# Summing sorted edge chunks in PSUM banks picked by registers, with one-hots made eight at a time

## The chip, the cores and the metric

The kernel runs on one core of a Trainium2 chip. The metric is the device time of one execution in microseconds, the median of several runs.

## The reference

A chain of four graph layers over 1250 nodes with 512 features and one list of 40000 edges (`src`, `dst`, a type and a weight). Each layer adds a graph part and an attention part to x, then a part with 8 experts. What matters here are the three sums over edges:

```python
# L0: mean over neighbours, three layers
deg = jnp.maximum(segment_sum(ones_like(dst), dst, num_segments=n), 1.0)[:, None]
h_neigh = segment_sum(h[src], dst, num_segments=n) / deg
rst = relu(h @ W_self[l] + h_neigh @ W_neigh[l] + b[l])
# L1: sum over neighbours
agg = segment_sum(h[send], rec, num_segments=h.shape[0])
# L3: sum over neighbours, weighted
m = feature[src] * edge_w
agg = segment_sum(m, dst, num_segments=feature.shape[0])
```

Both sums are products with a dense matrix of 1250 x 1250: `adj[s, d]` counts the edges from s to d, and the weight matrix holds the sum of their weights. L2 is different: it gathers rows by edge and uses one count for each pair of type and target.

## The kernel before

Nodes lie in 10 tiles of 125 (`TP`, `NT`). The pair of a source tile and a target tile is a bucket (`NB` = 100), numbered source tile first. The kernel builds both dense matrices on the chip. Edges lie as 125 partitions x 320 columns (`EC`).

**Keys and ranks** (lines 1046 to 1226): every edge gets a place in an order sorted by bucket, where each bucket begins a new chunk of 128 places (`NCH` = 412 chunks). `lane` is the place in the chunk, `chunk` the chunk's number, `bucket_of` the bucket of each chunk. VectorE, TensorE and GpSimd work in steps of 8 columns. The counts for L2 go out to `count_table`, x goes out to `x_table`, and SyncE waits for both (1227, 1228) ahead of the gate.

A gate is a meeting of all engines: each drains and waits until the others have arrived; `pool=True` includes GpSimd.

**Sort** (1244 to 1289): for each of the 320 columns VectorE compares an iota with `lane` (one-hot of 128) and with `chunk` (one-hot of 412) and makes two more one-hots scaled by the node numbers within their tiles; ScalarE makes two scaled by the high and low half of the weight; TensorE multiplies the four with the chunk one-hot and adds up in banks 0 to 3. Four sets of buffers. The sums are copied to `slots`: for each place the edge's s, d, weight high and weight low. Ahead of this GpSimd clears `sums` (1238), 25000 floats in each partition, and then scatters the edge records to `edge_table` with 320 indirect DMAs (`scatter_edges`, 770).

**Bucket products** (1291 to 1334): for each of the 412 chunks VectorE makes the one-hots of s and d (1301, 1302), ScalarE multiplies that of d by both halves of the weight (1321, 1322), TensorE makes two products into bank n mod 8 (1332, 1334), and VectorE reads the bucket's number into a register (1310) and adds the bank to that bucket's part of `sums` (1315).

**Conversion** (1337 to 1371): for each of 10 row blocks ScalarE and VectorE round the counts to `adj` and split the weights into two halves of 16 bits, and SyncE stores these to `weight_table` through two buffers. L3 loads them much later.

**Degrees** (1384 to 1428): x is loaded back, weights are loaded; 30 products of a block of ones with `adj` give the degrees, VectorE takes the maximum and the reciprocal; `transposes` (428 to 451) makes `xT` and splits xn into the halves `xs`. Then L0's three layers run: `aggregate` (1413), products with W (328), norm.

After them the edge records are read back (1473) and GpSimd gathers the count of each edge with 352 indirect DMAs (949), beside the L0 experts and what follows. L2 makes rows for all types (`expert_products` with `stage_rows`, 2019 to 2024) and sums them by edge (`messages`); that needs the gathered counts.

## Time and profile before

| | us |
|---|---|
| median of 3 runs | 4819.52 (4818.35 to 4826.03) |
| the profiled execution | 4814.74 |
| its span, first to last instruction | 4813.0 |
| TensorE busy | 3544.0 (74%) |
| VectorE busy | 2377.1 (49%) |
| ScalarE busy | 1500.5 (31%) |
| GpSimd busy | 1376.1 (29%) |

The rows use short names: PE is TensorE's products and PEld its weight loads, DVE is VectorE, ACT ScalarE, POOL GpSimd, SP SyncE; a q behind a name is that engine's sequencer, which handles registers and semaphores and issues DMAs. L1315 is line 1315. "out<-in" are the tiles written and read. Durations of neighbouring instructions of one engine overlap, so what an instruction costs in a stream is the distance of two starts.

### The profile page before, as it was taken

The numbers are of one execution on the slowest core, as the hardware profiler recorded it, in microseconds if no ns is written. First come the engines' busy times: TensorE is split into PE (matmuls) and PEld (weight loads), VectorE is DVE, ScalarE is ACT, GpSimd is POOL, SyncE is SP. The second block draws the span as 40 slices with busy tenths as digits, with TensorE's granted clock in tenths as the row PEclk, the third lists the DMA queues.
The fourth block names the chain that finished last, engine by engine and source line by source line (L and its number), as shares of the span: only waits on it lengthen the run. The fifth ranks groups of instructions, "written<-read, shape, count | busy, mean of one in ns | idle before, by whom it ended". The sixth has DMA issues, their size and how long they took to land.

```text
span 4813.0 us, 52234 instructions
## 1 busy us (share of the span) xinstructions
PE 3544.0 (74%) x16380; PEld 2016.6 (42%) x16380; DVE 2377.1 (49%) x5444; ACT 1500.5 (31%) x3184; POOL 1376.1 (29%) x1339
## 2 busy tenths in 40 slices
PE   2766896662888459787897987776873778768994
PEld 1443333331444336455554652222451346435662
DVE  5399998884333563533454103333247121345664
ACT  2202777773111100132232220000511142316773
POOL 1088777700000477740000007775001000010002
PEclk9856995555989679898798999999886888878997
DMA  1000000002000000100001346765103100016664
GB/s 67 20 7 2 4 4 4 4 1 88 21 18 18 30 10 26 36 27 18 27 17 44 125 136 199 202 201 148 35 9 110 39 22 14 1 37 216 223 221 151
DMA packets 171594, 311.10 MB, mean 65 GB/s; under 512 B 37194, under 2 KB 57662, under 8 KB 171024
## 3 DMA queue, kind: packets, MB, share of 16 engines
q1 hardware_dynamic: 97760, 174.99, 10.6%
q0 software_dynamic: 58624, 104.44, 8.6%
q10 hardware_dynamic: 15024, 29.40, 1.7%
q8 instruction: 92, 1.51, 0.1%
q14 instruction: 94, 0.77, 0.1%
HBM read 259.70 MB, written 48.64 MB: 64 GB/s over the span
## 4 chain that ended last, share of the span: by engine, by line
PE 51%; DVE 23%; POOL 6%; issue 5%; DMA 5%; ACT 4%; DVEq 2%; SPq 2%; ACTq 0%; POOLq 0%; PEldq 0%; PEld 0%
PE ps L328 25%; PE ps L337 9%; PE ps L1413 4%; PE ps L2502 4%; DVE lane_field L1257 3%; DVE sums L1315 3%; PE ps L2008 2%; POOL gathered L1956 2%; DMA gathered<-rel_table,index_stage 2%; POOL pair_hot L1160 2%; DVE chunk_hot L1255 2%; DVE lane_hot L1253 2%; DVE chunk_hots L1301 1%; PE ps L2225 1%; DVE stats L550 1%
## 5 line engine op out<-in xcount | busy, mean ns | idle before, releaser
L328 PE MATMUL ps<-weights_split,xT 128*125 128x512 f16 (+1 forms) x3240 | 701.1, 378 | 14.8 <-DVEq L267 11.4
L1956 POOL DMA_INDIRECT gathered<-rel_table,index_stage x352 | 353.6, 1005 | 864.6 <-DVE index_stage L1965 769.6
L328 PEld LDWEIGHTS ps<-weights_split,xT 128*125 128x125 f16 x3240 | 439.2, 139 | 264.3 <-issue 35.2
L2008 PE MATMUL ps<-gathered,weighted_hot 128*125 128x512 f32 x704 | 345.3, 639 | 143.9 <-DMA gathered<-rel_table,index_stage 130.9
L770 POOL DMA_INDIRECT edge_table<-record_stage,slot_stage x320 | 384.3, 1201 | 121.9 <-issue 86.4
L949 POOL DMA_INDIRECT count_stage<-count_table,row_stage x352 | 359.4, 1021 | 134.3 <-issue 99.3
L1279 PE MATMUL ps<-chunk_hot,lane_field 125*128 125x412 f16 x1280 | 264.4, 342 | 58.0 <-DVE lane_field L1257 52.9
L1332 PE MATMUL ps<-chunk_hots 128*125 128x250 f16 x412 | 193.0, 468 | 147.0 <-ACT chunk_hots L1322 143.8
L2008 PEld LDWEIGHTS ps<-gathered,weighted_hot 128*125 128x125 f32 x704 | 134.3, 200 | 354.6 <-issue 287.4
L148 DVE TENSOR_TENSOR weights_split<-weights_in,weights_split 128x2048 f16<-128x2048 f32 (+1 forms) x55 | 123.1, 2249 | 296.0 <-ACT weights_split L135 296.0
L337 PE MATMUL ps<-xT,weights_split 128*128 128x417 f16 (+1 forms) x1296 | 240.4, 348 | 26.9 <-DVEq L267 12.5
L1267 ACT ACTIVATE lane_field<-lane_hot,w_high 125x128 f16<-125x128 f16 x320 | 128.5, 402 | 322.0 <-DVE lane_hot L1253 318.9
L2527 DVE TENSOR_TENSOR weights_split<-weights_in,weights_split 128x2048 f16<-128x2048 f32 x68 | 155.9, 2292 | 106.6 <-ACT weights_split L2522 106.6
L526 ACT ACTIVATE rstd<-rstd 125x10 f32<-125x10 f32 x10 | 2.1, 212 | 654.0 <-DVE rstd L555 654.0
L1315 DVE TENSOR_TENSOR sums<-ps,sums 125x250 f32 x412 | 172.4, 418 | 67.1 <-issue 44.6
L1981 DVE TENSOR_TENSOR x<-ps,x 125x512 f32 x88 | 60.8, 691 | 287.8 <-PE ps L2008 287.8
L2410 POOL DMA_INDIRECT rel_table<-xn,place x20 | 23.8, 1191 | 618.2 <-SPq L267 612.4
L1321 ACT ACTIVATE chunk_hots<-chunk_hots,slots 128x125 f16<-128x125 f16 x412 | 165.2, 401 | 101.5 <-DVE chunk_hots L1302 100.3
L337 PE MATMUL ps<-group_xT,weights_split 128*128 128x256 f16 x1632 | 184.6, 275 | 13.4 <-ACT group_hT L2535 7.4
L135 ACT ACTIVATE weights_split<-weights_in 128x2048 f16<-128x2048 f32 (+1 forms) x55 | 102.4, 1872 | 295.3 <-DVEq L1621 150.9
L1279 PEld LDWEIGHTS ps<-chunk_hot,lane_field 125*128 125x128 f16 x1280 | 101.5, 98 | 220.9 <-DVE lane_field L1257 167.0
L518 PE MATMUL ps<-ident,xn 125*128 125x125 f32 x360 | 81.7, 396 | 151.7 <-DVE xn L571 125.7
(506 smaller groups left out, 6745.7 us busy)
## 6 DMA issues: line engine op xcount, KB each, us to landing
weights_in<-in_L_ffn_we SPq DMA_DIRECT2D x68, 1024.0 KB, 5.7
rel_table<-rel_out ACTq DMA_DIRECT2D x80, 250.0 KB
weights_in<-in_L_ffn_W SPq DMA_DIRECT2D x18, 512.0 KB, 4.6
group_rows<-rel_table SPq DMA_DIRECT2D x17, 512.0 KB, 6.2
pick_table<-group_out ACTq DMA_DIRECT2D x17, 512.0 KB, 5.1
weights_in<-in_L_ffn_experts SPq DMA_DIRECT2D x8, 1024.0 KB, 5.5
weights_in<-in_L_gnn_W_rel SPq DMA_DIRECT2D x8, 1024.0 KB, 6.7
weights_in<-in_L_ffn_tv_W SPq DMA_DIRECT2D x16, 512.0 KB, 4.9
```

Of the source, the lines that this page charges most:

```text
L328: last = pe.matmul(dst, srcT[:, a, k, tile_of(t)], w[:, b, k, :], start=start, stop=stop and k == k_blocks - 1 and a == 1)
L337: last = pe.matmul(dst, w[:, a, k, f * 128:(f + 1) * 128], srcT[:, b, k, lo:lo + n], start=k == 0 and a + b == 0, stop=k == k_blocks - 1 a ...
L770: pool.indirect_dma_start(edge_table, bass.IndirectOffsetOnAxis(ap=slot_stage[:, b, j:j + 1], axis=0), record_stage[:, b, j, :], None).the ...
L949: pool.indirect_dma_start(count_stage[:, b, j:j + 1], None, count_table, bass.IndirectOffsetOnAxis(ap=row_stage[:, b, j:j + 1], axis=0)).t ...
L1279: last = pe.matmul(ps[:, f, 0:NCH], lane_field[:, b, f], chunk_hot[:, b], start=n == 0, stop=n == EC - 1)
L1315: dve.tensor_tensor(a, ps[0:TP, n % 8, 0:2 * TP], a, ALU.add).then_inc(added, 1)
L1321: act.activation(hot[:, n % 4, 2], hot[:, n % 4, 1], ACT.Copy, scale=slots[:, 2, n:n + 1])
L1332: pe.matmul(ps[0:TP, n % 8, 0:2 * TP], h[:, 0], h[:, 1:3].rearrange("p a n -> p (a n)"), start=True, stop=False)
L1413: last = pe.matmul(ps[:, b, 0:n], xs[:, part, t, f * 128:(f + 1) * 128], adj[:, t, lo:lo + n], start=t + part == 0, stop=t == NT - 1 and p ...
L1956: pool.indirect_dma_start(got[:, s, j, :], None, table, bass.IndirectOffsetOnAxis(ap=index[:, s, j:j + 1], axis=0)).then_inc(rows_in[s], 16)
L2008: last = pe.matmul(bank(s), hot[:, s, j, :], got[:, s, j, :], start=j == 0, stop=j == GJ - 1)
L2502: last = pe.matmul(bank(4 + t, 128), hT[:, pa, KD * h + k, t * 128:(t + 1) * 128], wd[:, pb, k, :], start=h == 0 and k + pa + pb == 0, sto ...
```

## The change

Sort: eight columns are one step. Two sets of buffers, each for eight columns. The one-hot of the lane is made once for eight columns; the two scaled by node numbers are products with it (two tensor-tensor instructions of 8 x 128). The chunk one-hots remain eight instructions, now 416 wide, as `NCH` is rounded to a multiple of 8. GpSimd splits xn into `xs` beside this. The slots stay in PSUM, banks 0 to 3, apart from the low half of the weight, which is copied for GpSimd.

Bucket products: the one-hots of 8 chunks come from one comparison on VectorE (s and d, 2000 elements) and two products (weight high on VectorE, weight low on GpSimd, 1000 elements each). There is one product on TensorE for each chunk, 375 columns wide (count, weight high, weight low). It adds to one of banks 4 to 7, picked by the bucket's number, which TensorE reads into registers four at a time. ScalarE follows bucket by bucket: when the bucket's last chunk is done, it copies the bank to `adj` and to a row buffer, and clears the bank. A full row block goes out to `weight_sums` as it is. `sums`, its memset and the conversion stage are gone.

Moved: `split_weights` makes the two halves of the weights on GpSimd beside L2's relation products, between two new gates. The scatter starts behind the bucket products. The gather and the reading back of the records come behind the L0 experts. x and xT keep their place in memory, so x is not stored and loaded again and the transposes after the degrees go; the degree sums use banks 4 to 6 and have no gate behind them. SyncE's waits for `count_table` and x go as well.

```diff
-NCH += -NCH % 4
+NCH += -NCH % 8
...
+        def split_weights(c):
+            parts = sbuf(c, "weight_parts", [TP, 2, 2, N])
+            half = sbuf(c, "weight_half", [TP, 2, 2, N], F16)
...
+            @block.gpsimd
+            def _(pool):
+                def fetch(i):
+                    pool.dma_start(parts[:, i % 2], weight_sums[:, tile_of(i), :].rearrange("a p n -> p a n")
+                                   ).then_inc(parts_in[i % 2], 16)
+                fetch(0)
+                for i in range(NT):
+                    b = i % 2
+                    link = chain(pool, split_chain, 3 * i)
+                    if i + 1 < NT:
+                        fetch(i + 1)
+                    pool.wait_ge(parts_in[b], 16 * (i // 2 + 1))
+                    link(pool.tensor_tensor(parts[:, b, 0], parts[:, b, 0], parts[:, b, 1], ALU.add))
+                    if i >= 2:
+                        pool.wait_ge(half_out[b], 16 * (i // 2))
+                    link(pool.tensor_copy(half[:, b, 0], parts[:, b, 0]))
+                    link(pool.tensor_tensor(half[:, b, 1], parts[:, b, 0], half[:, b, 0], ALU.subtract))
+                    pool.dma_start(weight_table[:, tile_of(i), :].rearrange("a p n -> p a n"), half[:, b]).then_inc(half_out[b], 16)
+                for b in range(2):
+                    pool.wait_ge(half_out[b], 16 * (NT // 2))
...
+                    dve.tensor_scalar(bucket_from_1[:], ps[0:1, 5, 0:NCH], float(NB - 1), 1.0, ALU.min, ALU.add)
+                    dve.tensor_scalar(bucket_end[:], last_chunk[0:1, :], 1.0, None, ALU.add)
...
-                        sp.wait_ge(counts_stored, 16)
-                        sp.wait_ge(x_stored, 16)
...
-            pool.memset(sums[:], 0.0).then_inc(sums_blank, 1)
-        scatter_edges(0, EC // SC)(block)
...
-                        bucket = dve.value_load(bucket_of[0:1, n:n + 1], min_val=0, max_val=NB - 1)
-                        dve.wait_ge(built, n + 1)
-                        if n:
-                            dve.wait_ge(added, n)
-                        a = sums[:, bass.ds(bucket, 1), :].rearrange("p o w -> p (o w)")
-                        dve.tensor_tensor(a, ps[0:TP, n % 8, 0:2 * TP], a, ALU.add).then_inc(added, 1)
...
-                        pe.matmul(ps[0:TP, n % 8, 0:2 * TP], h[:, 0], h[:, 1:3].rearrange("p a n -> p (a n)"),
-                                  start=True, stop=False)
-                        pe.matmul(ps[0:TP, n % 8, TP:2 * TP], h[:, 0], h[:, 3], start=False, stop=True).then_inc(built, 1)
...
+                    for i in range(STEPS):
+                        b = i % 2
+                        if i >= 2:
+                            dve.wait_ge(sorted_upto, Q * (i - 1))
+                        dve.tensor_tensor(lane_hot[:, b], iota_ch[0:TP, 0:128].rearrange("p (o n) -> p o n", o=1)
+                                          .to_broadcast([TP, Q, 128]),
+                                          lane[:, Q * i:Q * (i + 1)].rearrange("p (q o) -> p q o", o=1)
+                                          .to_broadcast([TP, Q, 128]), ALU.is_equal).then_inc(lane_ready, 1)
+                        for q in range(Q):
+                            dve.tensor_scalar(chunk_hot[:, b, q], iota_ch[0:TP, :], chunk[:, Q * i + q:Q * i + q + 1], None,
+                                              ALU.is_equal)
+                        dve.wait_ge(lane_ready, i + 1)
+                        for f, one in ((0, s_one), (1, d_one)):
+                            dve.tensor_tensor(lane_field[:, b, f], lane_hot[:, b],
+                                              of_step(one, i).to_broadcast([TP, Q, 128]), ALU.mult).then_inc(ends_ready, 1)
...
+                    for i in range(STEPS):
+                        act.wait_ge(lane_ready, i + 1)
+                        for q in range(Q):
+                            for f, w in ((2, w_high), (3, w_low)):
+                                last = act.activation(lane_field[:, i % 2, f, q], lane_hot[:, i % 2, q], ACT.Copy,
+                                                      scale=of_step(w, i)[:, q])
+                            last.then_inc(weights_ready, 1)
+                @block.gpsimd
+                def _(pool):
+                    for t in range(NT):
+                        pool.tensor_copy(xs[:, 0, t, :], xn[:, t, :]).then_inc(tokens_high, 1)
+                        pool.wait_ge(tokens_high, t + 1)
+                        pool.tensor_tensor(xs[:, 1, t, :], xn[:, t, :], xs[:, 0, t, :], ALU.subtract)
+                @block.tensor
+                def _(pe):
+                    for i in range(STEPS):
+                        b = i % 2
+                        pe.wait_ge(ends_ready, 2 * i + 2)
+                        for q in range(Q):
+                            pe.wait_ge(weights_ready, Q * i + q + 1)
+                            for f in range(4):
+                                last = pe.matmul(ps[:, f, 0:NCH], lane_field[:, b, f, q], chunk_hot[:, b, q],
+                                                 start=i + q == 0, stop=i == STEPS - 1 and q == Q - 1)
+                            last.then_inc(sorted_upto, 1)
...
+        CB, BANKS = 8, 4
+        with ExitStack() as c:
+            hot = sbuf(c, "chunk_hots", [128, 2, CB, 4, TP], F16)
+            sums = sbuf(c, "weight_rows", [TP, 2, 2, N])
...
+                def spread(v, n):
+                    return v.rearrange("p f (n o) -> p n f o", o=1).to_broadcast([128, CB, n, TP])
+                @block.vector
+                def _(dve):
+                    dve.memset(half_one[:], 1.0)
+                    dve.memset(hot[:], 0.0).then_inc(hots_blank, 1)
+                    for k in range(NCH // CB):
+                        b, g = k % 2, slice(CB * k, CB * (k + 1))
+                        dve.wait_ge(built, max(CB * (k - 1), 0) + 1)
+                        dve.tensor_tensor(
+                            hot[:, b, :, 0:2, :], iota_one.rearrange("p (o u n) -> p o u n", o=1, u=1)
+                            .to_broadcast([128, CB, 2, TP]), spread(ps[:, 0:2, g], 2), ALU.is_equal).then_inc(ends_hot, 1)
+                        dve.wait_ge(ends_hot, k + 1)
+                        dve.tensor_tensor(hot[:, b, :, 2:3, :], hot[:, b, :, 1:2, :], spread(ps[:, 2:3, g], 1),
+                                          ALU.mult).then_inc(highs_hot, 1)
+                @block.gpsimd
+                def _(pool):
+                    pool.wait_ge(low_slot_in, 1)
+                    for k in range(NCH // CB):
+                        b, g = k % 2, slice(CB * k, CB * (k + 1))
+                        pool.wait_ge(ends_hot, k + 1)
+                        pool.tensor_tensor(hot[:, b, :, 3, :], hot[:, b, :, 1, :],
+                                           low_slot[:, g].rearrange("p (n o) -> p n o", o=1).to_broadcast([128, CB, TP]),
+                                           ALU.mult).then_inc(lows_hot, 1)
+                @block.tensor
+                def _(pe):
+                    pe.wait_ge(hots_blank, 1)
+                    for k in range(BANKS):
+                        last = pe.matmul(ps[0:TP, 4 + k, 0:3 * TP], hot[:, 0, 0, 0], hot[:, 0, 1, 0:3].rearrange("p f n -> p (f n)"),
+                                         start=True, stop=True)
+                    last.then_inc(built, 1)
+                    at_least_1 = pe.alloc_register("at_least_1")
+                    for n in range(NCH):
+                        h = hot[:, n // CB % 2, n % CB]
+                        if n % 4 == 0:
+                            _, buckets = nc.values_load_multi_w_load_instructions(
+                                bucket_from_1[0:1, n:n + 4], engines=[mybir.EngineType.PE], min_val=1, max_val=NB,
+                                skip_runtime_bounds_check_because="counted on chip and clipped to the number of buckets")
+                        if n % CB == 0:
+                            pe.wait_ge(highs_hot, n // CB + 1)
+                            pe.wait_ge(lows_hot, n // CB + 1)
+                        pe.reg_alu(at_least_1, buckets[n % 4], 1, ALU.max)
+                        pe.wait_ge(cleared, at_least_1)
+                        pe.matmul(ps[0:TP, bass.ds(buckets[n % 4] % BANKS + 4, 1), 0:3 * TP].rearrange("p o n -> p (o n)"),
+                                  h[:, 0], h[:, 1:4].rearrange("p a n -> p (a n)"), start=False, stop=True,
+                                  skip_group_check=True).then_inc(built, 1)
+                @block.scalar
+                def _(act):
+                    act.activation(low_slot[:], ps[:, 3, 0:NCH], ACT.Copy).then_inc(low_slot_in, 1)
+                    act.sem_inc(cleared, BANKS)
+                    for q in range(NB):
+                        i, cols = q // NT, slice(TP * (q % NT), TP * (q % NT + 1))
+                        if q % NT == 0 and i >= 2:
+                            act.wait_ge(sums_out[i % 2], 16 * (i // 2))
+                        if q < NB - 1:
+                            act.wait_ge(built, act.value_load(bucket_end[0:1, q:q + 1], min_val=1, max_val=NCH + 1))
+                        else:
+                            act.wait_ge(built, NCH + 1)
+                        v = ps[0:TP, 4 + (q + 1) % BANKS, 0:3 * TP].rearrange("p (f n) -> p f n", f=3)
+                        act.activation(adj[:, i, cols], v[:, 0, :], ACT.Copy)
+                        act.activation(sums[:, i % 2, :, cols], v[:, 1:3, :], ACT.Copy).then_inc(row_ready, 1)
+                        act.wait_ge(row_ready, q + 1)
+                        act.activation(v, ones[0:TP, 0:TP].rearrange("p (o n) -> p o n", o=1).to_broadcast([TP, 3, TP]),
+                                       ACT.Copy, scale=0.0).then_inc(cleared, 1)
...
+                        sp.wait_ge(row_ready, NT * (i + 1))
+                        sp.dma_start(weight_sums[:, tile_of(i), :].rearrange("a p n -> p a n"), sums[:, i % 2]
+                                     ).then_inc(sums_out[i % 2], 16)
...
+        scatter_edges(0, EC // SC)(block)
...
+            @block.tensor
+            def _(pe):
+                for b, (lo, n) in enumerate(CHUNKS):
+                    for t in range(NT):
+                        last = pe.matmul(ps[:, 4 + b, 0:n], half_one[:], adj[:, t, lo:lo + n], start=t == 0, stop=t == NT - 1)
+                    last.then_inc(degree_sums, 1)
+            @block.vector
+            def _(dve):
+                for b, (lo, n) in enumerate(CHUNKS):
+                    dve.wait_ge(degree_sums, b + 1)
+                    dve.tensor_scalar(degree_all[:, lo:lo + n], ps[:, 4 + b, 0:n], 1.0, None, ALU.max
+                                      ).then_inc(degree_chain, 1)
+                    dve.wait_ge(degree_chain, 2 * b + 1)
+                    dve.reciprocal(degree_all[:, lo:lo + n], degree_all[:, lo:lo + n]).then_inc(degree_chain, 1)
+                dve.wait_ge(degree_chain, 6)
...
-            transposes(xn, xT, KD, tokens=xs)
...
-            gather_counts(0, NC // SC)(block)
...
+            gather_counts(0, NC // SC)(block)
...
+            gate(pool=True)
+            split_weights(c)
...
+            gate(pool=True)
         messages(rel_table, F_RELSRC, x, None, "L2")
```

## Rows read from the trace of the kernel before

**Rows 1.** The page, its first line.
```profile
span 4813.0 us, 52234 instructions
```
**Rows 2.** Windows by stage: the second line names the columns.
```profile
core 0: us, PE busy (x) PEld busy (x) DVE busy (x) ACT busy (x) POOL busy (x), PEclk, DMA share, GB/s
...
437.00:731.00 294.00, 264.38 (x1280) 101.51 (x1280) 292.90 (x1280) 221.91 (x640) 225.27 (x226) 0.99 0.08 4
731.00:1117.00 386.00, 236.41 (x824) 118.29 (x824) 318.12 (x1238) 281.48 (x826) 174.43 (x176) 0.51 0.05 3
1117.00:1174.00 57.00, 0.00 (x0) 0.00 (x0) 17.86 (x15) 17.67 (x15) 0.00 (x0) 0.50 0.30 110
...
2655.00:2868.00 213.00, 207.41 (x960) 130.96 (x960) 16.04 (x7) 60.42 (x87) 0.00 (x0) 0.99 0.36 121
```
**Rows 3.** Timeline ahead of the sort: start, duration, engine, line, what; idle time before.
```profile
416.13 20.94 POOL L1238 MEMSET sums<- 125x25000 f32 x1 [10.68 <-SPq L267]
416.15 20.97 DVE L1253 TENSOR_SCALAR lane_hot<-iota_ch,lane 125x128 f16<-125x128 f16 x1 [5.26 <-SPq L267]
```
**Rows 4.** Timeline in the sort, VectorE and TensorE.
```profile
479.02 3.14 PE L1279 MATMUL ps<-chunk_hot,lane_field 125*128 125x412 f16 x16 [0.26 <-DVE lane_field L1257]
...
727.16 0.24 DVE L1253 TENSOR_SCALAR lane_hot<-iota_ch,lane 125x128 f16<-125x128 f16 x1
727.33 0.32 DVE L1255 TENSOR_SCALAR chunk_hot<-iota_ch,chunk 125x412 f16<-125x412 f16 x1
727.56 0.30 DVE L1257 TENSOR_SCALAR lane_field<-iota_ch,lane,s_one 125x128 f16<-125x128 f16 x1
727.79 0.58 DVE L1257 TENSOR_SCALAR lane_field<-iota_ch,lane,d_one 125x128 f16<-125x128 f16 x1
728.01 0.40 DVE L1253 TENSOR_SCALAR lane_hot<-iota_ch,lane 125x128 f16<-125x128 f16 x1
```
**Rows 5.** Groups of instructions, 218 to 416 us: count, busy us, mean ns, idle before.
```profile
L1173 DVE TENSOR_TENSOR dst_hot<-iota_ch,d_one 125x1000 f16<-125x1000 f16 x40 | 59.1, 1479 | 3.5 <-ACTq L267 0.4
...
L1070 DVE TENSOR_TENSOR d_tiles<-iota_tile,tile_f 125x3200 f16<-125x3200 f32 x1 | 3.5, 3484 | 0.0
```
**Rows 6.** Lines 1310 and 1315 (ns min/median/max), and the last additions in the timeline.
```profile
L1310 DVEq TENSOR_LOAD <-bucket_of x412: 297/299/562, 732.7 to 1115.1; - x138
L1310 DVEq FUSED_REGOPS  x412: 190/190/216, 733.3 to 1115.4; - x138
...
L1315 DVEq FUSED_REGOPS  x412: 57/57/71, 734.1 to 1115.8; - x138
...
1113.38 0.42 DVE L1315 TENSOR_TENSOR sums<-ps,sums 125x250 f32 x1 [0.52 <-PE ps L1334]
1114.21 0.42 DVE L1315 TENSOR_TENSOR sums<-ps,sums 125x250 f32 x1 [0.41 <-DVE sums L1315]
```
**Rows 7.** Two lines of GpSimd's elementwise work: ns min/median/max, first and last start.
```profile
L1163 POOL TENSOR_TENSOR kind_hot<-d_tiles,types x40: 1257/1260/2220, 259.4 to 404.2; 125x640 f16<-125x640 f16 x40
...
L2172 POOL TENSOR_TENSOR x<-x,lnb_all x10: 1262/1711/1738, 3674.3 to 3688.0; 125x512 f32<-125x512 f32 x10
```
**Rows 8.** Timeline from the conversion to the first aggregate product.
```profile
1119.30 46.91 SPq L1369 DMA_DIRECT2D weight_table<-weights_half  x10
1174.25 7.79 PE L1402 MATMUL ps<-adj,half_one 125*128 125x417 f16 x30 [60.04 <-DVE half_one L1390]
1174.58 0.15 PEld L1402 LDWEIGHTS ps<-adj,half_one 125*128 125x128 f16 x1 [0.20 <-issue]
1174.92 0.15 PEld L1402 LDWEIGHTS ps<-adj,half_one 125*128 125x128 f16 x1 [0.20 <-issue]
...
1222.42 0.88 PE L1413 MATMUL ps<-adj,xs 125*128 125x417 f16 x2 [3.91 <-ACTq L267]
```
**Rows 9.** The indirect DMAs of scatter and gather: count, ns, first and last start.
```profile
L770 POOL DMA_INDIRECT edge_table<-record_stage,slot_stage x320: 1182/1187/1426, 438.5 to 957.6; - x160
...
L949 POOL DMA_INDIRECT count_stage<-count_table,row_stage x352: 940/944/3288, 1605.1 to 2112.2; - x176
```

211 lines of the change are left out of this document (50 added, 161 removed).

## The prediction

> **What bounds the kernel now.** I read the page for the span first [rows 1]; the profiled execution took 4814.7 us around a span of 4813.0, and the median of the runs shown is 4819.5, so a difference worked out in the span is taken over to the median unchanged. Then I cut the stretch that the change touches into windows [rows 2]: sorting 437 to 731, bucket products 731 to 1117, conversion 1117 to 1174, degrees and transposes 1174 to 1222 [rows 8]. In the first, VectorE is busy 292.9 of 294 us and is the bound. In the second no engine is full (VectorE 318, ScalarE 281, TensorE 236 at the granted clock 0.51, that is the lower level, 1.2 GHz): a chain binds. In the third all engines are idle two thirds of the time. The chain and the timeline say the rest: ahead of the sort VectorE waits 5.26 us for SyncE and then 20.97 us behind GpSimd's memset [rows 3]; a sort step of 0.84 to 0.92 us is four VectorE instructions started 0.17, 0.23, 0.23, 0.22 us apart [rows 4], while TensorE's four products need about 0.71.
>
> **Sort.** Removed: the wait for two DMAs (5.26 becomes a gate's 0.6, -4.7 us) and the memset (-21.0) [rows 3], whose place in memory isn't needed any more. The slots stay in PSUM, which drops their copy. Per batch of 8 columns VectorE then has 8 comparisons of the 416-wide kind at 0.235 [rows 4] and three tensor-tensor products of 1024 elements. Their nearest row is 3200 elements in 3.484 us, 1.09 ns each [rows 5], so 1.1 us: 8 x 0.235 + 3 x 1.1 = 5.2 us. A dearer row is the 1000-element one with GpSimd working beside it, 1.48 us [rows 5, 7]; with it a batch is 6.3 us. I take 5.2, because GpSimd is idle after the first few batches here: the scatter is moved out. TensorE has 32 products of 416 columns: 0.173 each at 2.4 GHz, and at most 0.196, from 16 in 3.14 us with some waiting in it [rows 4]. I take 0.177, near the clock's price: 5.66 us. ScalarE's 16 activations at 0.3 are 4.8. So TensorE becomes the bound, barely: 40 x 5.66 = 226. Added: VectorE's first batch 5.2, the start at the lower clock 2.5, a gate 1, and the splitting of xn on GpSimd, 10 copies and 10 subtractions of 512 elements, some 20 us at 1.26 to 1.71 us for a subtraction [rows 7]. The two engines do shut each other out: the memset held VectorE for its whole length [rows 3]. Between 0 and 20 us, I take 8, since two engines alternate and TensorE has work queued. Sum 243, against 295.4 (437.1 to 732.5): -52.
>
> The Trainium skill (SBUF — State Buffer, "Who interferes with whom") says that a VectorE instruction with two SBUF inputs contends with a GpSimd instruction that reads SBUF, and one with a single SBUF input outside the two-port modes does not. The 1.48 against 1.1 us of rows 5 agrees; by this rule the bucket stage below, whose VectorE inputs are one from SBUF and one from PSUM, is free of it, and the sum stays.
>
> **Bucket products.** Before, 412 chunks take 384 us, 0.93 each, on a chain of two one-hots, an addition of 0.42 and a register load [rows 6]. Now a batch of 8 chunks passes: VectorE ends, 2000 elements, 2.2 us; then GpSimd lows, 1000 elements, at 1.97 ns (640 in 1.26) 2.0 us [rows 7], beside VectorE's highs 1.1; then 8 products on TensorE; and only then may VectorE write that buffer again. There are two buffers, so the period is half of this loop. The product itself is 375 columns, 0.31 us at the lower level (417 columns every 0.34) [rows 8], and its clock will stay low. The sequencer is the unknown: the trace has no TensorE instruction addressed by a register. VectorE's register load is 0.299, its arithmetic 0.190, the address arithmetic 0.057, and where nothing else stands between, load to use to next load repeats every 0.83 us [rows 6], so some 0.05 lies between any two. A product now has a maximum, a wait, address arithmetic, a weight load and the product: 0.35 to 0.50, I take 0.42; and every fourth a load of four registers, 0.35 if like the single one, 1.2 if it costs four. Eight: 8 x 0.42 + 2 x 0.35 = 4.1, of which one load hides in a wait. Loop: (2.2 + 2.0 + 3.8 + 0.5 for four hand-overs) / 2 = 4.25; the sequencer alone is 4.1. I take 4.3 us per batch. Cheapest: 0.31 per product, 3.6 per batch; dearest: four full loads and 0.5 per product, 6.4.
>
> ScalarE per bucket: copies of 125 and 250 elements and a clear of 375. Its 826 activations of about 125 elements were busy 281 us, 0.34 each [rows 2]; I estimate 0.34, 0.45 and 0.55, and 1.5 us with a wait between; 100 buckets are 150 us, in the shade of 224, and four banks even out the short buckets. With 52 batches: memset of the one-hots, 8000 elements at the 0.84 ns of rows 3, 6.7; blank products 1.6; first batch 8.2; 51 x 4.3 = 219.3; last bucket 1.5; last row's DMA 8, for twice the bytes of a 5.2 us one (ten in 52 us) [rows 8]; a gate 1. Sum 246 where 441.7 (732.5 to 1174.2) were: -195. This contains the whole conversion stage, whose 53 us are paced by its DMAs; its rows now leave beside the products.
>
> **Degrees and transposes.** Before, from the first degree product (1174.25) to the first aggregate product (1222.42) 48.2 us go by, of which 7.8 are the 30 products [rows 8]; reciprocal, transposes, splitting of xn and weights follow. Now x, xT and xs are in place, the degree sums lie in banks 4 to 6, and TensorE goes straight on: 9 us, -39. If VectorE's reciprocals came late, four banks would cover about 15 us. Cover gone: at most 10 us.
>
> **What is moved.** Scatter (519 us from 438.5) and count gather (508 us from 1605.1) are GpSimd's alone [rows 9]. The scatter now starts at the degrees and has the three layers, the expert routing and the experts, about 730 us, to run in. The stage that reads its records back is moved with the gather and costs the same at its new place. The gather starts behind the L0 experts and must end before the new gate ahead of the relation products, 690 us on. Both fit. VectorE beside such DMA issues ran 0.918 per step against 0.84 to 0.86 [rows 4]; it is busy only a third of the layers, so 0 to 8 us, I take 2. The split of the weights: per row block two additions or subtractions of 1250 elements at 2.5 to 3.3 ns and a copy, 7 to 12 us, and two DMA starts of 1.2 to 3: 97 to 186 us in all, beside 213 us of relation products on TensorE [rows 2, 7]. Hidden; two gates, 2 us. Together +4.
>
> **Sum.** -25.7 - 52 - 195 - 39 + 4 = -308: 4819.5 becomes 4511.
>
> **Rivals.** (1) The load of four registers costs four loads. TensorE's sequencer is then the bound: 8 x 0.42 + 2 x 1.2 = 5.8 us a batch, 52 x 1.5 = +78; with 0.5 a product 6.4, +109: 4589 to 4620. For it speaks that VectorE's single load has no part that looks shared; against it, that one instruction may fetch neighbours at once. In the Trainium skill (Runtime: NRT & Kernel Launch, "Instruction fetch mechanics") a load is about 200 ns per register even in bulk; by that, as an estimate, four are 0.8 us and the batch 5.0, +36, so 4547; the 0.299 us for one register in rows 6 neither confirms nor excludes it. (2) TensorE's register work hides under the 0.31 us product: 3.6 a batch, -36, and the sort at 5.5, -6: 4469. (3) VectorE keeps the sort at 6.3 a batch, as in its dear row: +26 and 8 for collisions: 4545. (4) GpSimd's moved work spills over a gate: the split at 186 us plus landings, or the gather, +30 to +50: 4550. (5) Slower than before: each register-addressed product waits out the one before, because it can't be prepared ahead: 0.83 us of load-to-use as in rows 6 plus 0.47 of a finished product, 1.3 us, 10.4 a batch, 52 x 6.1 = +317: 4828. It decides from 1.2 us a product. Against it: VectorE's loads ran during its additions. (6) The change doesn't do what it says, since banks picked by registers need a free bank each: if ScalarE's clear were late at each short bucket, 80 of them at 0.5 us, +40; four banks speak against it.
>
> **How the numbers follow.** Forecast 0.50 (own range 4475 to 4550), rival 1 0.21, rival 2 0.14, rivals 3, 4 and 6 together 0.12, rival 5 0.02, anything else 0.01. The likeliest gives 4511. The range takes in rival 2 and nearly all of rival 1: 4460 to 4625. Faster by over 0.2% (9.6 us, about what a measurement can tell): 0.97; within it 0.01; slower 0.02.
>
> **What would show it.** Sort: a batch of 5.7 us, TensorE's releaser seldom VectorE, granted clock 1.0. Buckets: a batch of 4.3 us at clock 0.5, TensorE waiting for GpSimd or VectorE in each; if it only waits for "issue" and the batch is near 6, rival 1. First aggregate product about 9 us after the first degree product. No engine waiting for GpSimd at the gates around the relation products. Wrong would make it above all the cost of a register on TensorE, then a clear that can't keep up.

## The result, and the profile after

| | before | after |
|---|---|---|
| median, us | 4819.1 | 4540.2 (4536.1 to 4545.1, 4 runs) |
| ratio, 95% interval | | 0.942 (0.940 to 0.944) |
| profiled execution, us | 4814.7 | 4542.9 |
| its span, us | 4813.0 | 4541.2 |

The change takes 279 us away, where 308 were forecast. The spans differ by 271.8, and by stage (boundaries are first starts of the lines named in [rows 2, 3, 8, 9] and of those that answer to them; the sort before counts from 437.1, where VectorE goes on behind the memset, since its two instructions that had begun at 416 were held until then) they do so like this:

| stretch | before | after | difference | forecast |
|---|---|---|---|---|
| up to the sort's first instruction | 437.1 | 412.4 | -24.7 | -25.7 |
| sort | 295.4 | 243.9 | -51.5 | -52 |
| bucket products (and conversion) to the first degree product | 441.7 | 235.3 | -206.4 | -195 |
| degrees to the first aggregate product | 48.2 | 7.75 | -40.4 | -39 |
| from there to the first relation product | 1432.8 | 1434.7 | +1.8 | +2 |
| first relation product to the first gathered product of L2 | 228.0 | 271.0 | +43.0 | +2 |
| from there to the end | 1929.8 | 1936.2 | +6.4 | 0 |

All parts that the change was made of came out within 1 us of the forecast or better. What is missing sits in one stage that the change doesn't compute: the relation products.

The page of the changed kernel: span, and two groups (count and shape | busy us, mean ns | idle before and what ended it).
```profile
span 4541.2 us, 47770 instructions
...
L329 PE MATMUL ps<-weights_split,xT 128*125 128x512 f16 (+1 forms) x3240 | 713.6, 382 | 45.2 <-ACT rel_out L2051 29.9
...
L1380 PE MATMUL ps<-chunk_hots 128*125 128x375 f16 x416 | 155.0, 531 | 57.7 <-POOL chunk_hots L1357 30.0
```
Before, the first group (then L328) had 701.1 us busy and 14.8 idle. Now there are 30 us of waiting for ScalarE's copy of a relation row, and 12.5 us more of busy time for the same 3240 products, since the clock fell behind the pauses (granted 0.85 between 2362 and 2390 us). The waits of that stretch, 2320 to 2600 us (us in total, times, longest), and three rows of its timeline:
```profile
ACT rel_out L2051 <- DMA rel_table<-rel_out: 150.7, 59, 8.3
...
POOL weight_parts L956 <- DMA weight_parts<-weight_sums: 74.8, 6, 17.3
...
ACT rel_out L2051 <- PE ps L329: 35.2, 19, 2.0
...
PE ps L329 <- ACT rel_out L2051: 29.9, 14, 5.4
```
```profile
2407.47 0.27 ACTq L2055 DMA_DIRECT2D rel_table<-rel_out  x1
2414.21 0.60 ACT L2051 ACTIVATE rel_out<-ps 125x512 f32<-125x512 f32 x1 [6.91 <-DMA rel_table<-rel_out]
...
2414.86 4.49 PE L329 MATMUL ps<-weights_split,xT 128*125 128x512 f16 x12 [4.51 <-ACT rel_out L2051]
```
ScalarE can't copy a row out of its bank, because the store that last used the row buffer isn't done; so the bank isn't free, and TensorE stands. Before, ScalarE waited for no store here, only for TensorE:
```profile
ACT rel_out L2019 <- PE ps L328: 144.0, 74, 2.1
```
The window after the change, with granted clock, share and rate of the DMA engines at the end, against 0.99, 0.36 and 121 in [rows 2], and against 0.96, 0.39 and 133 over the whole 228.0 us that the stage took before:
```profile
2334.00:2605.00 271.00, 219.88 (x960) 133.90 (x960) 22.42 (x19) 60.62 (x87) 91.67 (x56) 0.92 0.55 182
```

The sort, VectorE's first step and a later one (start, duration; compare [rows 4]):
```profile
412.40 1.23 DVE L1283 TENSOR_TENSOR lane_hot<-iota_ch,lane 125x1024 f16<-125x1024 f16 x1 [1.46 <-SPq L268]
413.54 4.83 DVE L1288 TENSOR_SCALAR chunk_hot<-iota_ch,chunk 125x416 f16<-125x416 f16 x8
418.30 2.17 DVE L1292 TENSOR_TENSOR lane_field<-lane_hot,s_one 125x1024 f16<-125x1024 f16 x1
...
503.64 1.23 DVE L1283 TENSOR_TENSOR lane_hot<-iota_ch,lane 125x1024 f16<-125x1024 f16 x1 [0.27 <-PE ps L1320]
504.78 1.98 DVE L1288 TENSOR_SCALAR chunk_hot<-iota_ch,chunk 125x416 f16<-125x416 f16 x8
506.69 1.22 DVE L1292 TENSOR_TENSOR lane_field<-lane_hot,s_one 125x1024 f16<-125x1024 f16 x1
...
509.27 1.23 DVE L1283 TENSOR_TENSOR lane_hot<-iota_ch,lane 125x1024 f16<-125x1024 f16 x1 [0.23 <-PE ps L1320]
```
A later step lasts 5.63 us (503.64 to 509.27), and VectorE waits a quarter of a microsecond for TensorE in it. In the first one the same eight comparisons take 4.83 instead of 1.98: GpSimd is splitting xn until 438.

The bucket stage: its prologue, a steady batch, and TensorE's load of four registers (count, ns min/median/max).
```profile
658.17 6.72 DVE L1340 MEMSET chunk_hots<- 128x8000 f16 x1 [1.61 <-issue]
...
666.50 2.24 DVE L1344 TENSOR_TENSOR chunk_hots<-iota_ch,ps 128x2000 f16<-128x2000 f16 x1 [1.61 <-PE ps L1365]
...
791.94 2.24 DVE L1344 TENSOR_TENSOR chunk_hots<-iota_ch,ps 128x2000 f16<-128x2000 f16 x1 [0.32 <-PE ps L1380]
...
792.70 2.99 PE L1380 MATMUL ps<-chunk_hots 128*125 128x375 f16 x8 [0.80 <-ACT ps L1400]
...
795.73 2.24 DVE L1344 TENSOR_TENSOR chunk_hots<-iota_ch,ps 128x2000 f16<-128x2000 f16 x1 [0.32 <-PE ps L1380]
...
796.49 0.97 PEld L1380 LDWEIGHTS ps<-chunk_hots 128*125 128x125 f16 x4 [1.32 <-issue]
796.50 2.95 PE L1380 MATMUL ps<-chunk_hots 128*125 128x375 f16 x8 [0.81 <-POOL chunk_hots L1357]
...
797.93 0.97 PEld L1380 LDWEIGHTS ps<-chunk_hots 128*125 128x125 f16 x4 [0.47 <-issue]
...
798.04 1.86 POOL L1357 TENSOR_TENSOR chunk_hots<-chunk_hots,low_slot 128x1000 f16<-128x1000 f16 x1 [1.93 <-DVE chunk_hots L1344]
```
```profile
L1372 PEldq TENSOR_LOAD <-bucket_from x104: 327/333/1655, 664.9 to 877.1; - x104
```
A batch is the loop that the forecast describes, with cheaper products: ends 2.24, lows 1.86, products 3.0, and 0.5 between them, over two buffers, is 3.8 us; seen is 3.79 (791.94 to 795.73). Over all 51 distances it is 4.02 us (666.5 to 871.7), 12 us more in sum than at the steady rate; where they come from is found below.

### The profile page after: what moved, and what is told of

The parts are those of the page before. It is cut to its first block, busy times and chain, and to the rows that moved or that the text cites. A ratio compares the mean times of both kernels' runs of the same rounds, so it can differ in the third digit from the quotient of the medians.

```text
span 4541.2 us, 47770 instructions
## 1 busy us (share of the span) xinstructions
PE 3424.2 (75%) x15936; PEld 1986.5 (44%) x15936; DVE 2137.1 (47%) x3440; ACT 1264.1 (28%) x2625; POOL 1590.1 (35%) x1460
## 4 chain that ended last, share of the span: by engine, by line
PE 57%; DVE 13%; POOL 8%; DMA 8%; issue 5%; ACT 4%; SPq 2%; DVEq 1%; ACTq 1%; POOLq 0%; PEldq 0%; PEld 0%
PE ps L329 24%; PE ps L338 10%; PE ps L1320 4%; PE ps L2535 4%; PE ps L1445 4%; DMA rel_table<-rel_out 4%; POOL gathered L1986 3%; PE ps L2038 2%; POOL pair_hot L1190 2%; PE ps L1380 2%; DMA gathered<-rel_table,index_stage 2%; PE ps L2258 1%; PE ps L325 1%; DVE stats L551 1%; POOL kind_hot L1193 1%
## 5 line engine op out<-in xcount | busy, mean ns | idle before, releaser
L329 PE MATMUL ps<-weights_split,xT 128*125 128x512 f16 (+1 forms) x3240 | 713.6, 382 | 45.2 <-ACT rel_out L2051 29.9
L771 POOL DMA_INDIRECT edge_table<-record_stage,slot_stage x320 | 401.3, 1254 | 121.9 <-issue 86.4
L338 PE MATMUL ps<-xT,weights_split 128*128 128x417 f16 (+1 forms) x1296 | 243.8, 352 | 26.7 <-DVEq L268 12.5
L1320 PE MATMUL ps<-chunk_hot,lane_field 125*128 125x416 f16 x1280 | 229.5, 342 | 18.0 <-DVE lane_field L1292 18.0
L1357 POOL TENSOR_TENSOR chunk_hots<-chunk_hots,low_slot 128x1000 f16<-128x1000 f16 x52 | 96.5, 1856 | 340.9 <-DVE chunk_hots L1344 340.9
L1380 PE MATMUL ps<-chunk_hots 128*125 128x375 f16 x416 | 155.0, 531 | 57.7 <-POOL chunk_hots L1357 30.0
L338 PEld LDWEIGHTS ps<-xT,weights_split 128*128 128x128 f16 x1296 | 129.5, 100 | 140.8 <-issue 29.9
L1445 PE MATMUL ps<-adj,xs 125*128 125x417 f16 (+1 forms) x960 | 176.3, 347 | 11.9 <-ACTq L268 11.9
## 6 DMA issues: line engine op xcount, KB each, us to landing
weight_sums<-weight_rows SPq DMA_DIRECT2D x10, 1220.7 KB
weight_parts<-weight_sums POOLq DMA_DIRECT2D x10, 1220.7 KB, 23.0
```

What stands on the lines that cost most here:

```text
L329: last = pe.matmul(dst, srcT[:, a, k, tile_of(t)], w[:, b, k, :], start=start, stop=stop and k == k_blocks - 1 and a == 1)
L338: last = pe.matmul(dst, w[:, a, k, f * 128:(f + 1) * 128], srcT[:, b, k, lo:lo + n], start=k == 0 and a + b == 0, stop=k == k_blocks - 1 a ...
L771: pool.indirect_dma_start(edge_table, bass.IndirectOffsetOnAxis(ap=slot_stage[:, b, j:j + 1], axis=0), record_stage[:, b, j, :], None).the ...
L1320: last = pe.matmul(ps[:, f, 0:NCH], lane_field[:, b, f, q], chunk_hot[:, b, q], start=i + q == 0, stop=i == STEPS - 1 and q == Q - 1)
L1380: pe.matmul(ps[0:TP, bass.ds(buckets[n % 4] % BANKS + 4, 1), 0:3 * TP].rearrange("p o n -> p (o n)"), h[:, 0], h[:, 1:4].rearrange("p a n ...
L1445: last = pe.matmul(ps[:, b, 0:n], xs[:, part, t, f * 128:(f + 1) * 128], adj[:, t, lo:lo + n], start=t + part == 0, stop=t == NT - 1 and p ...
```

## The experiments

Each edit starts from the changed kernel (4540.2 us). A ratio's interval is 0.0016 either way, some 8 us, so small effects are read from the trace; where no ratio is given, the kernel was executed once. "Relation stage" is the time from the first copy of a relation row to the first gathered product: 225.1 us before the change, 268.0 after it. That is 3 us shorter than in the expectations, which count from the first product.

### What delays the relation products?

The split's arithmetic without its transfers (it runs on made-up numbers, and zeros are stored earlier):
```diff
-                fetch(0)
...
-                    pool.dma_start(weight_table[:, tile_of(i), :].rearrange("a p n -> p a n"), half[:, b]).then_inc(half_out[b], 16)
+                link(pool.memset(parts[:], 0.5))
```


> Left out: the transfers of the weights' split. Its 30 GpSimd instructions run beside the relation products as before, on made-up numbers; zeros are stored to the table of weights much earlier, so L3's sum over edges comes out as zero. Looked at: the time from the first relation product to the first gathered product, 228.0 us before the change and 271.0 after it. Theory T (the split's transfers delay the stores of relation rows, and those have only four buffers): 228, the kernel about 4497 us. Rival G (GpSimd's arithmetic slows ScalarE or TensorE by their shared access to memory): it stays at 271, the kernel at 4540.

Its counterpart, the transfers without the arithmetic (zeros are stored):
```diff
-                    link(pool.tensor_tensor(parts[:, b, 0], parts[:, b, 0], parts[:, b, 1], ALU.add))
-                    link(pool.tensor_copy(half[:, b, 0], parts[:, b, 0]))
-                    link(pool.tensor_tensor(half[:, b, 1], parts[:, b, 0], half[:, b, 0], ALU.subtract))
```


> The counterpart: all 20 transfers of the split stay, its 30 GpSimd instructions are left out, and what is stored is zeros, so L3's sum over edges comes out as zero. Theory T: the relation stage stays near 271 us or gets a little longer, since the transfers follow one another without pauses, 265 to 280, the kernel 4535 to 4550. Rival G: 228 us and 4497.

Measured: without transfers 4493.9 us and a relation stage of 225.3; with transfers alone 4542.0 and 270.5. The window of the first, with GpSimd's arithmetic in it (75.65 us busy):
```profile
2335.00:2563.00 228.00, 207.41 (x960) 130.96 (x960) 24.11 (x19) 60.03 (x87) 75.65 (x37) 0.96 0.39 133
```
TensorE is busy 207.41 us for its 960 products, to the hundredth what it was before the change [rows 2]. Theory T holds and G falls: the loss is the 18.8 MB of the split (ten reads of 1220.7 KB, ten writes of 610.4 KB) beside the stores of rows. GpSimd's arithmetic costs nothing there.

More buffers for the rows:
```diff
-            rel_out = sbuf(c, "rel_out", [TP, 4, D])
+            rel_out = sbuf(c, "rel_out", [TP, 10, D])
...
-                return act.activation(rel_out[:, u % 4, :], bank(u % 4), ACT.Copy)
+                return act.activation(rel_out[:, u % 10, :], bank(u % 4), ACT.Copy)
```


> One size changed: ten buffers and ten semaphores for the stores of relation rows instead of four; the result is complete. A row comes every 2.59 us and is 250 KB, so its stores need 99 GB/s. If the split's transfers only make single stores late (theory T as a matter of latency: ten buffers allow 26 us instead of 10), the stage returns to 228 to 235 us, the kernel to 4497 to 4505. If the stores get less than they need for as long as the split lasts (T as a matter of share), six more buffers absorb 6 x 2.6 = 16 us at most: stage 255, kernel 4524. Rival G: 271 and 4540.

Measured: 4533.3 us (ratio 0.941, 0.939 to 0.942, which overlaps that of the change), relation stage 266.0. The 228 to 235 us of the theory of latency didn't come, and even the 16 us that share would have left to win shrank to 2. The row of the stores' issue says where they went; before and after it is 268/269/592 and 268/269/1505:
```profile
L2055 ACTq DMA_DIRECT2D rel_table<-rel_out x80: 268/813/10942, 2337.1 to 2581.8; - x80
```
With more stores allowed at once ScalarE stands in the issue itself, up to 10.9 us, instead of ahead of it: 86.0 us of "issue" in 24 places. Why an issue blocks at that depth was not tested, and with it how many stores were really in flight stays unknown. So this run shows that more buffers don't help here; it doesn't separate late landings from a lack of rate. For a lack of rate speaks, without proving it, that the DMA engines' share in the changed kernel was 0.56 to 0.74 in the six stretches of 28 us while the split ran (2334 to 2502) and 0.31 to 0.34 behind it.

The split moved beside L1's experts, then beside L0's (the edit for L0's is shown):
```diff
-            gate(pool=True)
-            split_weights(c)
+            gate()
...
+                c.close()
+                seen = gates["arrivals"]
+                @block.gpsimd
+                def _(pool):
+                    pool.wait_ge(at_gate, seen)
+                split_weights(c)
...
                 expert_products(first["L0_exp"], I["L0_ffn_experts"], "vector", add_expert)
+                gate(pool=True)
```


> One part moved: the split of the weights runs beside L1's experts, behind the gather of the counts, where GpSimd had nothing to do for 190 us and no rows are stored; it waits for nobody there and the others meet it at a gate ahead of the relation products. Theories T and G alike: relation stage 228 us, L1's experts unchanged, kernel 4497 us. What would speak against: the experts' weights come late (1024 KB each), and the experts' stage grows by 5 to 30 us; or the split ends behind the gate, up to 10 us, since the gather ends at 2139 us and the gate stands at 2333.

> The split of the weights moved once more: beside L0's experts, where GpSimd has 195 us free between scatter and gather and the only other transfers are the experts' weights, 1024 KB each 26 us. Beside L1's experts it had cost 11 us, as the shared expert's weights came 12 us late. Theory T: relation stage as before the change, 228 us, L0's experts unchanged: -43 and a gate of 1, kernel 4498. Rival W (any weight load beside it comes late and stops TensorE): L0's experts grow by 5 to 15 us, kernel 4503 to 4513.

Measured: 4507.8 us beside L1's experts (ratio 0.936, 0.935 to 0.938), with a relation stage of 225.4 that begins 11 us later than it did: ScalarE waits 30.6 instead of 18.7 us for the shared expert's 512 KB of weights, and TensorE 24.4 instead of 11.3 behind it. Beside L0's experts it is 4493.7 us (0.933, 0.931 to 0.934), relation stage 225.2, its beginning where it was (2337.1 against 2337.0). The same 18.8 MB cost 43, 11 and nothing in three places. Rival W falls for L0's experts: their transfers have slack, those of the shared expert had none.

### What paces the bucket products?

```diff
-                        if n % 4 == 0:
...
-                                bucket_from_1[0:1, n:n + 4], engines=[mybir.EngineType.PE], min_val=1, max_val=NB,
+                            bucket_from_1[0:1, n:n + 1], engines=[mybir.EngineType.PE], min_val=1, max_val=NB,
```


> TensorE reads one register at a time: 416 loads instead of 104, all else as in the changed kernel. Measured there: a load of four registers 0.333 us, eight products in 2.99 us, a steady batch 3.78. Theory F (one load fetches four registers at the price of one): a group of four products is now 0.333 + 4 x 0.295; with four loads a product costs 0.295 + 0.333 = 0.63, a batch 5.0, and TensorE alone is the bound: 51 x (5.0 - 4.0) = +51, kernel about 4590. Rival H (loads hide under the running products anyway): a batch stays at 3.8 to 4.0 and the kernel at 4540. If a single load costs less than a fourfold one (theory P, price per register, 0.08 each): batch 3.8, kernel 4540 too, but then the loads' own rows show 0.08 to 0.15 us instead of 0.33.

Measured: 4643.3 us, +103. Two rows of its products and the row of its loads:
```profile
799.51 4.95 PE L1379 MATMUL ps<-chunk_hots 128*125 128x375 f16 x8 [0.16 <-issue]
804.62 0.57 PE L1379 MATMUL ps<-chunk_hots 128*125 128x375 f16 x1 [0.16 <-issue]
```
```profile
L1371 PEldq TENSOR_LOAD <-bucket_from x416: 294/300/1626, 665.7 to 982.4; - x139
```
A batch is 5.11 us: theory F holds, H and P fall. One register costs 0.300 us, four 0.333. But 415 products at an eighth of 5.11 are 265 us, and the products take 311 (671.9 to 983.0). In nine places a batch or two take 5 us more (5.12, 9.83, 5.38 in a row), and each lies at the issue of a row store. Away from them, from 710 to 722 and 734 to 743 us, loads take 0.294 to 0.308 us; the eight between 723 and 732, behind the store issued at 722.74, have a median of 0.914.

So the stores were moved behind the last product, and ScalarE's wait for them was left out (in the changed kernel no idle time of ScalarE ended with a store there):
```diff
-                        if q % NT == 0 and i >= 2:
-                            act.wait_ge(sums_out[i % 2], 16 * (i // 2))
...
-                    for i in range(NT):
-                        sp.wait_ge(row_ready, NT * (i + 1))
+                    sp.wait_ge(row_ready, NB)
+                    for i in range(NT):
```


> The ten stores of row blocks, 1220.7 KB each, are not spread over the bucket products but all issued behind the last one (eight of them then carry another block's weights, so L3's sum is not the reference's). With single register loads the run before showed loads of 0.30 us outside the stores and of 0.91 us in the middle, up to 1.6, while a store is under way, and ten stretches of 5 us lost; in the changed kernel fourfold loads take 0.33 and up to 1.65. Theory X (transfers out of memory slow TensorE's register loads): with no store under way all 104 loads but the first take 0.33 us and the bucket products, 207.5 us from first to last, get 10 x 1.2 = 12 us shorter, near 195. Rival F (the ten stretches are TensorE's instructions being fetched): they stay, products 205 to 208. Behind them some 100 us of stores follow in either case, so the kernel's time says nothing here: near 4620.

```profile
L1372 PEldq TENSOR_LOAD <-bucket_from x104: 327/332/518, 665.3 to 865.5; - x104
```
Measured: the slow loads are gone, and the products take 195.7 us from first to last (671.5 to 867.2) instead of 207.5. Fetching instructions is ruled out, and the stores are the cause. The 51 distances of VectorE's first instruction now have a mean of 3.79 us, the steady rate, though TensorE still waits for ScalarE's clears (11.4 us in 15 places): without stores, short buckets and clears cost nothing that shows. Theory X names TensorE's loads, and ScalarE's slowed down as well: its 99 loads of a bucket's end took up to 1.33 us with the stores spread and up to 0.49 without. How the 12 us divide between the two engines was not separated. The kernel's time, 4615.6, is that of the stores behind.

A third buffer:
```diff
-            hot = sbuf(c, "chunk_hots", [128, 2, CB, 4, TP], F16)
+            hot = sbuf(c, "chunk_hots", [128, 3, CB, 4, TP], F16)
...
-                        dve.wait_ge(built, max(CB * (k - 1), 0) + 1)
+                        dve.wait_ge(built, max(CB * (k - 2), 0) + 1)
```


> One size changed: three buffers of one-hots instead of two. Theory L (the loop over two buffers binds: ends 2.24 + lows 1.86 + products 3.0 and hand-overs, halved: 3.78 in steady batches): a third of the loop is 2.5, and VectorE's own 2.24 + 1.20 = 3.44 becomes the bound, -0.34 x 52 = -18 at most, kernel 4522 to 4528; VectorE then waits for nobody in long buckets. Rival S (TensorE's sequencer binds): no change, 4540. Rival C (ScalarE's clears in short buckets bind): the 24 waits for them remain or grow, and less than 10 us is won.

```profile
788.40 2.23 DVE L1344 TENSOR_TENSOR chunk_hots<-iota_ch,ps 128x2000 f16<-128x2000 f16 x1
790.67 1.20 DVE L1348 TENSOR_TENSOR chunk_hots<-chunk_hots,ps 128x1000 f16<-128x1000 f16 x1
791.78 2.23 DVE L1344 TENSOR_TENSOR chunk_hots<-iota_ch,ps 128x2000 f16<-128x2000 f16 x1
794.05 1.20 DVE L1348 TENSOR_TENSOR chunk_hots<-chunk_hots,ps 128x1000 f16<-128x1000 f16 x1
```
Measured: 4521.8 us (0.939, 0.937 to 0.941), first to last product 185.5 us instead of 207.5, the first 4 us later behind the longer memset. Steady batches are 3.38 us with VectorE never idle. Theory L holds. The waits for ScalarE's clear stay at 16.1 us (26 times, against 18.8 in 24), as rival C has it, but 22 us of products and 18 of the kernel's time were won where C allowed less than 10. The 51 distances have a mean of 3.59 us, 11 us in sum above 3.38, and all of it lies in eight places, each 2 to 6 us behind the issue of a row store: what is left is the cost of the stores, not one of short buckets.

### What does GpSimd cost the sort?

```diff
-                    for t in range(NT):
-                        pool.tensor_copy(xs[:, 0, t, :], xn[:, t, :]).then_inc(tokens_high, 1)
...
+                        t = k // 2
+                        if t < NT and k % 2 == 0:
+                            pool.tensor_copy(xs[:, 0, t, :], xn[:, t, :]).then_inc(tokens_high, 1)
...
```


> One part moved: GpSimd splits xn not in the sort but in the bucket stage, one instruction behind each of the first 20 products for the low half. Theory B (the two engines shut each other out in the sort: its first three batches took 10.5 us instead of 5.64, while in the bucket stage VectorE has one input in PSUM and isn't touched, and GpSimd has 1.9 us free per batch for at most 1.3): the sort ends 12 to 15 us earlier, the bucket stage is unchanged, kernel 4526. Rival D (the first batches are slow for another reason, as the clock or ScalarE's start): the sort is unchanged, kernel 4540. Rival E (the contention moves along): the bucket stage grows by 5 to 15 us, kernel 4530 to 4540; VectorE's 2.24 us or GpSimd's 1.86 us get longer in the first 20 batches.

```profile
411.58 1.23 DVE L1283 TENSOR_TENSOR lane_hot<-iota_ch,lane 125x1024 f16<-125x1024 f16 x1 [1.46 <-POOLq L277]
412.72 1.98 DVE L1288 TENSOR_SCALAR chunk_hot<-iota_ch,chunk 125x416 f16<-125x416 f16 x8
414.62 1.22 DVE L1292 TENSOR_TENSOR lane_field<-lane_hot,s_one 125x1024 f16<-125x1024 f16 x1
```
Measured: 4529.5 us (0.940, 0.939 to 0.942). The first step is as fast as a later one, and from the sort's first instruction to the start of its last product are 232.4 us instead of 243.3. In the bucket stage the products take 207.4 us as before, and the longest of VectorE's 52 comparisons is 2.239 us, also as before. Theory B holds with 11 us, a little under the 12 to 15 expected; D and E fall.

### All together

> Everything that won, together, and complete: three buffers of one-hots (-18.5 alone), xn split in the bucket stage (-10.7 alone), the split of the weights beside L0's experts (-46.5 alone), and two small ones not run yet: only the 1000 elements of the one-hots that the blank products read are cleared (6.7 us becomes 0.9), and the last row block leaves in three pieces as its buckets get ready (its 11.8 us become 4 to 6). If the parts don't touch each other: 4540.2 - 18.5 - 10.7 - 46.5 - 5.8 - 7 = 4452. Rival: GpSimd's splitting of xn lies between products for the low half and with three buffers VectorE no longer leaves it 1.9 us a batch but 1.5, for up to 1.3: the first 20 batches get 0.3 us longer, 4458. Before the change 4819.

> The combined kernel, but TensorE reads eight registers with one load, 52 loads instead of 104. By theory F a load of eight costs about what one of four does (0.30 for one, 0.333 for four: 0.011 for each further register, so 0.38), and half as many loads meet a row store. The bound is VectorE's 3.44 a batch, so only the batches beside a store gain, 10 x 0.6 = 6 us at most: 4446 to 4452. Rival: the price grows in steps with the number of registers (0.66 for eight): no change, 4452.

The two small edits of the first, and what distinguishes the second:
```diff
-                    dve.memset(hot[:], 0.0).then_inc(hots_blank, 1)
+                    dve.memset(hot[:, 0, 0], 0.0)
+                    dve.memset(hot[:, 0, 1], 0.0).then_inc(hots_blank, 1)
...
+                    for lo, hi in ((0, 5), (5, 8), (8, 10)):
+                        sp.wait_ge(row_ready, NT * (NT - 1) + hi)
+                        sp.dma_start(weight_sums[:, tile_of(NT - 1), TP * lo:TP * hi].rearrange("a p n -> p a n"),
+                                     sums[:, 1, :, TP * lo:TP * hi]).then_inc(sums_out[1], 16)
```
```diff
-                        if n % 4 == 0:
+                        if n % 8 == 0:
```
Measured: 4445.7 us (4444.7 to 4450.9, ratio to before 0.923, 0.922 to 0.924) and 4445.0 (0.922, 0.921 to 0.924). The combined kernel is faster than the one before the change by 373 us and than the changed one by 94; the parts add up (4452 expected). Its first 20 batches last as long as with three buffers alone, within 0.07 us, so the rival's 0.3 us more for each falls. The end of the bucket stage in the first kernel, and the load of eight in the second:
```profile
843.03 0.25 SPq L1412 DMA_DIRECT2D weight_sums<-weight_rows  x1
847.73 8.01 PE L1431 MATMUL ps<-adj,half_one 125*128 125x417 f16 x30 [5.31 <-SPq L268]
```
```profile
L1373 PEldq TENSOR_LOAD <-bucket_from x52: 587/596/2968, 646.7 to 833.3; - x52
```
From the last bucket product to the degrees 5.6 us go by instead of 12.9. Eight registers cost 0.596 us, near twice the 0.333 of four: the rival's steps. A wider load saves little (0.596 for 0.67): the batches' 51 distances add up to 181.8 us instead of 185.6, and the kernel's time is the same within its interval.

## Why the prediction missed a tenth of the gain

**Ahead of the sort**: -24.7 against -25.7; the gate cost 1.46 us, not 0.6.

**Sort**: 243.9 against 243. TensorE is the bound, barely, as worked out: 5.63 us a step against 5.66. The collision with GpSimd was taken at 8 us and measured 11. Rival 3 (VectorE at 6.3) fell. By the rule of the Trainium skill (SBUF — State Buffer, "Who interferes with whom") a tensor-scalar can also enter a two-port mode and then shuts GpSimd out or is shut out, though it reads one input. The 4.83 against 1.98 us of the eight comparisons agrees, and so does the bucket stage, where products with one input in PSUM stayed at 2.24 and 1.20 us beside GpSimd.

**Bucket products**: -206.4 against -195. The mechanism held (a loop over two buffers, TensorE's sequencer close behind), the mis-sized term is the product: 0.42 us was taken. In a steady batch the weight loads of the first four products begin at 796.49 and those of the second four at 797.93; with one register load of 0.333 between them that leaves (1.44 - 0.333) / 4 = 0.28 for each product. That is 3.8 a batch where 4.3 stood, between the forecast and rival 2. One term that the sum had at nothing took back part of it: register loads slowed by the row stores, 12 us. TensorE's waits for a clear add up to 18.8 us, but with the stores out of the way 11.4 us of them remain and the steady rate is kept all the same, so rival 6 fell too. From the issue of the last row's store to the degrees 11.8 us go by, where 9 stood (8 and a gate). Rival 1 fell: four registers cost what one does, within 0.033 us. Rival 5 fell with it. The clock stayed low (0.51), as said.

**Degrees**: 7.75 against 9.

**What is moved**: +51 against +4, and this is the step that failed. The prediction priced the split as GpSimd time, 97 to 186 us beside 213, and found it hidden. That it would be hidden was right: GpSimd was done 165 us after its start, 98 us ahead of its next work, and no engine waited for it at a gate. That 165 lies in the range is luck, since the range was one of work alone: ten rows at 2.39 + 1.23 + 2.56 and two issues of 1.2 us are 85 us, and the rest is mostly waiting for its own reads (74.8 us). What wasn't priced are the transfers, 18.8 MB into a stage that already moved 121 GB/s and stores each row through four buffers. The stage grew by 43 us, and all of it goes away with the transfers. The term that was missing is the price of these bytes to a stage whose engines wait for its own stores. Rival 4 named the place and the size (+30 to +50) for a reason that was wrong: nothing spilled over a gate. Scatter and gather did fit; the 1435 us that hold them grew by 1.8. Of the 6.4 us in the stretches behind, 5 lie in L2's sums over edges, where five other kernels with the change lie between 468.3 and 472.0, against 473.2 here and 468.1 before: not a cost of the change that these runs can show.

That the median, 4540.2, still lies in the prediction's own 4475 to 4550 is in part luck: the buckets gave back 11 of the 47 us that the moved work cost more than forecast, and without them the time would have been some 4552.

## What to carry to other kernels

Work that is moved "beside" a stage brings its transfers with it: compare bytes and the share of the DMA engines in the target stage, and ask what there is released only by a store or a load, as you would for an engine's time. If something waits for each store, count that store's buffers as its cover, and don't count on more of them: ten instead of four won 2 us of the 43 here. For a double-buffered loop write the loop's sum and each engine's own sum side by side: here they were 3.8 for the loop, 3.4 for VectorE and 3.0 for TensorE, and one more buffer moved the bound from the first to the second. And a wait in a trace is not yet a cost: TensorE waited 11.4 us for clears in the run without stores beside the products, and the loop kept its steady rate.

## What the runs showed of the hardware

- A register load on TensorE took 0.300 us for one register, 0.333 for four and 0.596 for eight. The Trainium skill (Runtime: NRT & Kernel Launch, "Instruction fetch mechanics") has about 200 ns for each register even in bulk; here the measurement decides, at 0.30 for the first and 0.01 for each of the next three.
- A register load got slower while a 1220.7 KB store out of the chip's memory was under way. With one register it took 0.914 us in the median of the eight behind one store, up to 1.6 in the run, and 0.294 to 0.308 away from it. With four, the longest took 1.655 with the stores spread and 0.518 with none; on ScalarE 1.33 and 0.49. Elementwise instructions didn't slow down beside it: the 52 of 2000 elements on VectorE lie between 2.230 and 2.239 us.
- The issue of a DMA on ScalarE's queue took 0.27 us in the median and at most 1.5 with four stores allowed in flight, and 0.81 and 10.9 with ten, while another queue moved 18.8 MB.
- The stage that lost 43 us to transfers shows a mean share of 0.55 of its DMA engines, and at most 0.74 in a stretch of 28 us: a mean well below 1 didn't mean that a transfer more is free.
